# Twelve tables looked up instead of ten, and dot products that return from DRAM as diagonals

## The chip, the cores and the metric

One core of a Trainium2 chip runs the whole program. The metric is the device time of one execution in microseconds (us), and the lower the better. Engines are named as the profile names them: PE is TensorE's matmul side and PEld its weight loads, DVE is VectorE, ACT is ScalarE, POOL is GpSimd, SP is SyncE, which only issues DMAs here. A small q behind a name (SPq, ACTq, POOLq) is the engine's queue of instructions that issue DMAs.

## The reference

A recommendation tower. Every one of 2048 samples has 32 integer features; feature f picks a row of 128 floats from table f. 23 tables have 1000 or 1250 rows, the others 12500 or 125000. The 32 rows of a sample are multiplied with each other in all pairs, and the 496 dot products, with 16 dense values behind them, go through three layers.

```python
e = jnp.stack([tbl_0[ids[:, 0]], ..., tbl_31[ids[:, 31]]], axis=1)   # 2048 x 32 x 128
dot = jnp.einsum('bnd,bmd->bnm', e, e)
z = dot[:, iu, ju]                                # the 496 pairs above the diagonal
h = jnp.concatenate([z, dense_ctx], axis=1)       # 2048 x 512
h = jnp.maximum(h @ W_top1 + b_top1, 0.0)         # 512 -> 512
h = jnp.maximum(h @ W_top2 + b_top2, 0.0)         # 512 -> 256
y = h @ W_top3                                    # 256 -> 1
```

## The kernel before

The batch is cut into 8 blocks of 256 samples, each of two halves (tiles) of 128. Rows of the tables reach the chip in two ways.

**Gathered.** 22 features (`GATHERED`) are fetched by indirect DMAs from POOL, one DMA for each feature and half (L252), 128 rows of 512 bytes in each. They land with a sample on each partition, so PE transposes them ("turns" them) against an identity matrix, four features at a time into one PSUM bank of two (`turn`, `trans`, L593), and ACT copies the bank into `embT` (`move_turned`, L458). `gathered` has room for all 44 tiles of a block, and a group is gathered again as soon as its turn is done. The index columns are copied by DVE (`next_rows`, L315).

**Looked up.** The 10 smallest tables (`LOOKED`) lie in SBUF all the time, split into a rounded part `high` and a rest `low`, in chunks of 125 rows: 8 chunks a table, 10 for the one of 1250 rows, 82 in all. For each chunk DVE compares the indices of the 256 samples with the chunk's number (`make_onehot`, L307), and PE multiplies `high` and `low` with that one-hot matrix (`look_up`, L581), 164 matmuls of 256 columns in a block. Two features share a PSUM bank of two (`looked`), which ACT copies into `embT` (`move_looked`, L465). One-hots lie in a ring of three whole tables.

**Dots.** `embT` holds for each sample a 128x32 matrix. `dot` (L606) multiplies it with itself for the 128 samples of a half: 128 matmuls of 32 columns, each fp32 matmul two records in the trace. Sample s * 32 + t writes the 32x32 product to partitions 32s to 32s + 31 and slot t of `dots`, two PSUM banks. From there DVE (s = 0, 1) and ACT (s = 2, 3) pack the products into `pairs`, five planes of 128 rows, in rectangles that cover each pair once or more (`LAYOUT`, `move_dots`, L198): for each s ten copies in three steps, where a step waits for the one before, as later rectangles overwrite unneeded parts of earlier ones. The dense values go to the free rows of `pairs` by a DMA (L223).

**Layers.** `layer1` (L616) multiplies the five planes with `w1_sb` in 4 chunks of 128 outputs, `layer2` (L625) 4 planes in 2 chunks, `layer3` (L636) makes one column for each half. ACT adds the bias and clips (`relu`, L483). They run one block behind the dots.

The order of the work is written out by hand for each engine, and engines meet at semaphores. `main_part` is the order of PE: in block k the lookups with one turn after every second, then layer 1 of block k-1 with a turn after each chunk, `dot(k, 0)`, turns and layer 2, and then the first two lookups of block k+1, the last turns, layer 3 and `dot(k, 1)`. Blocks 1 to 6 are one loop (`Fori`) on each engine; block 0, before it, and block 7, behind it, are written out, and block 7 ends with half a block at a time. Ahead of block 0 the tables are loaded (L214), rounded by ACT (`round_high`, L440) and subtracted by DVE (`split_low`, L302), and one-hots are made between them. The indices of a block's lookups are loaded to all partitions by one DMA (`row_sb`, L229) and shifted by L328.

Of the kernel before, what the change touches and what calls it, by code (L numbers as in the profile page):

```python
# [5 lines left out]
F32 = mybir.dt.float32  # L25
F16 = mybir.dt.float16
F32R = mybir.dt.float32r
I32 = mybir.dt.int32
# [12 lines left out]


FIRST_TILE = slice(0, P)
SECOND_TILE = slice(P, BS)
GROUP = 4
LOOKED = (3, 4, 5, 7, 13, 19, 20, 21, 29, 0)
LOOKED_ROWS = (1000,) * 9 + (1250,)
RP = 125
CHUNKS = tuple(n // RP for n in LOOKED_ROWS)
MAX_CHUNKS = max(CHUNKS)  # L50
GATHERED = tuple(f for f in range(FEATS) if f not in LOOKED)
ORDER = GATHERED + LOOKED
NG = len(GATHERED)
NL = len(LOOKED)
RING = 3
RAW = 3
FIRST_TURNS = 4
GROUPS = -(-NG // GROUP)
EARLY_ONEHOTS = RING + 4
CHUNK_AT = [sum(CHUNKS[:j]) for j in range(NL + 1)]  # L60

SLOT_CHUNKS = [max(CHUNKS[j::RING]) for j in range(RING)]
SLOT_AT = [sum(SLOT_CHUNKS[:j]) for j in range(RING + 1)]

ALIKE = [(j, j + CHUNKS.count(CHUNKS[j])) for j in range(NL) if j == 0 or CHUNKS[j] != CHUNKS[j - 1]]
assert NL % 2 == 0
LOOKED_BANKS = NL // 2
QUADS = 4
QT = P // QUADS
PLANES = 5  # L70
# [3 lines left out]
LAYOUT = (  # L74
# [3 lines left out]
)  # L78
UNDER = len(LAYOUT) - 1

DENSE_ROW = 25
DENSE_PLANE = 2
DENSE_PLANES = PLANES - DENSE_PLANE
# [4 lines left out]
SECOND_TURNS = C1 - (GROUPS - FIRST_TURNS)  # L88
assert SECOND_TURNS + 4 == GROUPS
# [3 lines left out]
def group(g):  # L93

    return range(g * GROUP, min((g + 1) * GROUP, NG))


def turns_after_lookup(j):

    return [j // 2] if j % 2 == 1 and j // 2 < FIRST_TURNS else []  # L100


def turns_after_chunk(c):

    return ((0, FIRST_TURNS + c),) if FIRST_TURNS + c < GROUPS else ((1, FIRST_TURNS + c - GROUPS),)


def build(nc, ids, lookup_ids, lookup_counts, row_counts, first_rows, tables, dense, eye, w1, b1, w2, b2, w3, out):
    with ExitStack() as ctx:
# [12 lines left out]
        rows = [sb(f"rows{h}", [P, FEATS], I32) for h in range(2)]  # L122
        gathered = sb("gathered", [P, 2, NG, P])
# [3 lines left out]
        lookup_rows = nc.dram_tensor("lookup_rows", (BLOCKS, NL * BS), F16).ap()  # L127
        row_sb = sb("row_sb", [P, NL, BS], F16)
        first_rows_sb = sb("first_rows_sb", [P, len(ALIKE)])
        onehot = sb("onehot", [P, SLOT_AT[RING], BS], F32R)  # L130
        high = sb("high", [P, CHUNK_AT[NL] * P], F32R)
        low = sb("low", [P, CHUNK_AT[NL] * P], F32R)
        embT = sb("embT", [P, BS, FEATS])
        pairs = sb("pairs", [P, PLANES, BS])

# [3 lines left out]
        eye_sb = sb("eye_sb", [P, P])  # L139
        w1_place = sb("w1_place", [P, RAW * MAX_CHUNKS * P])  # L140
        w1_sb = w1_place[:, 0:PLANES * H1].rearrange("p (r n) -> p r n", r=PLANES)

        raw = w1_place[0:RP].rearrange("p (s n) -> p s n", s=RAW)
        w2_sb = sb("w2_sb", [P, C1, H2])
        w3_sb = sb("w3_sb", [P, C2])
        b1_sb = sb("b1_sb", [P, C1])
        b2_sb = sb("b2_sb", [P, C2])
        h1T = sb("h1T", [P, C1, BS])
        h2T = sb("h2T", [P, C2, BS])
        y_sb = sb("y_sb", [P, TILES])  # L150

        dots = pb("dots", [P, QT, FEATS])
        trans = [pb(f"trans{k}", [P, GROUP, P]) for k in range(2)]
        hidden = [pb(f"hidden{k}", [P, H1]) for k in range(2)]
        looked = [pb(f"looked{k}", [P, 2, BS]) for k in range(2)]
        y_ps = hidden[0][:, BS:BS + BLOCK_TILES]
        last_y_ps = looked[0][:, 0, 0:BLOCK_TILES]

# [4 lines left out]
        rows_ready = sem("rows_ready")  # L163
# [9 lines left out]
        lookups = sem("lookups")  # L173
        looked_free = sem("looked_free")
        admitted = sem("admitted")
        eye_loaded = sem("eye_loaded")
# [607 lines left out]
```

## Time and profile before

| | us |
|---|---|
| median of three runs | 515.24 |
| lowest, highest of them | 514.03, 517.47 |
| profiled execution: span, first to last instruction | 508.8 |
| PE busy in it | 402.7 |
| POOL busy | 347.7 |
| DVE busy | 314.8 |
| ACT busy | 300.0 |

No time beside its span is given for the profiled execution. The median of the runs lies 6.4 us over the span; that is what lies around the instructions. Busy time is what an engine's instructions took, and idle time is only of interest where the end waits for it. In a merged row of the timeline or of the chain "x36" counts the instructions.

### The profile page before, as it was taken

Reading aid. Unit: us, or ns where it says so; the run is one execution under the profiler, and the core shown is the slowest. Engines: PE = TensorE matmul, PEld = TensorE weight load, DVE = VectorE, ACT = ScalarE, POOL = GpSimd, SP = SyncE. Lnnn points to the kernel's source line nnn. Section 1 sums busy time; section 2 is a strip of 40 time slices with the busy share of each in tenths; the row PEclk is TensorE's granted clock in tenths of the full one; section 3 lists DMA queues with packets and bytes.
Section 4 is the critical chain, followed back from the end, with each engine's and each line's share of the span. In section 5 each row is a group of like instructions: output and inputs, shape, how many; then the busy total and the mean of one; then the engine's idle time right before and its main releaser. Section 6 shows DMA issues by size and latency. Waiting matters only on the chain.

```text
span 508.8 us, 15692 instructions
## 1 busy us (share of the span) xinstructions
PE 402.7 (79%) x6328; PEld 369.5 (73%) x6328; DVE 314.8 (62%) x1056; ACT 300.0 (59%) x541; POOL 347.7 (68%) x356
## 2 busy tenths in 40 slices
PE   0297368897799969898779969898679969797547
PEld 0297268786689859797779858797679859796547
DVE  5596757857296466955486475955486484913380
ACT  3254566657295484746484484756485493846782
POOL 4777777777777777777777777777777777771000
PEclk9999969899789978899598988899798988899878
DMA  7766311221113111131113111131113111110000
GB/s 202 192 188 207 123 53 55 74 83 56 54 53 98 53 55 53 46 103 53 52 52 103 52 53 52 52 103 53 52 52 103 52 53 52 54 53 20 1 2 2
DMA packets 15822, 36.46 MB, mean 72 GB/s; under 512 B 7162, under 2 KB 7450, under 8 KB 15668
## 3 DMA queue, kind: packets, MB, share of 16 engines
q0 software_dynamic: 11264, 23.09, 15.9%
q1 hardware_dynamic: 3764, 12.20, 7.6%
q10 hardware_dynamic: 768, 0.80, 0.6%
q8 instruction: 19, 0.31, 0.3%
q14 instruction: 7, 0.06, 0.0%
HBM read 36.01 MB, written 0.05 MB: 71 GB/s over the span
## 4 chain that ended last, share of the span: by engine, by line
PE 51%; ACT 28%; issue 10%; DVE 7%; DMA 3%; SPq 1%; ACTq 0%; DVEq 0%
ACT pairs L198 21%; PE looked L581 18%; PE hidden L616 13%; PE dots L606 11%; DVE onehot L307 5%; PE trans L593 4%; ACT embT L458 4%; PE hidden L636 2%; DMA w_place<-tbl 2%; ACT embT L465 1%; DMA row_sb<-lookup_rows 1%; DVE low L302 1%; DVE pairs L198 1%; PE hidden L625 1%; ACT h2T L483 1%
## 5 line engine op out<-in xcount | busy, mean ns | idle before, releaser
L252 POOL DMA_INDIRECT gathered<-tbl,rows x352 | 347.5, 987 | 112.3 <-issue 103.6
L581 PE MATMUL looked<-onehot,high 125*128 125x256 f32 x656 | 184.1, 314 | 26.9 <-DVE onehot L307 24.4
L198 DVE COPY pairs<-dots 32x160 f32<-32x160 f32 (+7 forms) x340 | 138.5, 407 | 70.4 <-PE dots L606 64.5
L581 PE MATMUL looked<-onehot,low 125*128 125x256 f32 x656 | 177.5, 304 | 0.0
L307 DVE TENSOR_SCALAR onehot<-row_sb 125x256 fp32r<-125x256 f16 x656 | 149.4, 301 | 26.9 <-PE looked L581 25.6
L581 PEld LDWEIGHTS looked<-onehot,high 125*128 125x128 f32 x656 | 140.9, 215 | 30.2 <-issue 28.6
L198 ACT COPY pairs<-dots 32x160 f32<-32x160 f32 (+7 forms) x340 | 139.5, 410 | 34.4 <-PE dots L606 29.1
L581 PEld LDWEIGHTS looked<-onehot,low 125*128 125x128 f32 x656 | 140.7, 214 | 0.2
L593 PE MATMUL trans<-eye_sb,gathered 128*128 128x128 f32 x352 | 61.9, 301 | 54.5 <-ACT embT L458 52.8
L458 ACT COPY embT<-trans 128x512 f32<-128x512 f32 x96 | 95.7, 1003 | 12.9 <-PE trans L593 12.6
L465 ACT COPY embT<-looked 128x512 f32<-128x512 f32 x40 | 44.1, 1102 | 95.5 <-PE dots L606 48.2
L593 PEld LDWEIGHTS trans<-eye_sb,gathered 128*128 128x128 f32 x352 | 45.3, 155 | 62.8 <-ACT embT L458 38.1
L616 PE MATMUL hidden<-pairs,w_place 128*128 128x256 f32 (+1 forms) x360 | 77.7, 368 | 0.0
L616 PEld LDWEIGHTS hidden<-pairs,w_place 128*128 128x128 f32 x360 | 63.4, 202 | 5.9
L606 PE MATMUL dots<-embT 128*32 128x32 f32 x4096 | 55.7, 202 | 14.5 <-issue 10.8
L606 PEld LDWEIGHTS dots<-embT 128*32 128x32 f32 x4096 | 46.3, 111 | 24.8 <-issue 22.5
L483 ACT ACTIVATE h1T<-hidden,b_sb 128x256 f32<-128x256 f32 (+1 forms) x36 | 16.1, 450 | 37.8 <-PE hidden L616 37.8
L625 PE MATMUL hidden<-h1T,w_sb 128*128 128x256 f32 (+1 forms) x144 | 32.5, 375 | 5.4 <-ACT h1T L483 5.4
L328 DVE TENSOR_SCALAR row_sb<-row_sb,first_rows_sb 128x2304 f16<-128x2304 f16 (+1 forms) x16 | 8.4, 569 | 37.3 <-DMA row_sb<-lookup_rows 37.3
L625 PEld LDWEIGHTS hidden<-h1T,w_sb 128*128 128x128 f32 x144 | 25.5, 206 | 8.1 <-ACT h1T L483 5.6
L440 ACT CAST high<-w_place 125x1024 fp32r<-125x1024 f32 (+1 forms) x10 | 10.7, 1070 | 17.8 <-DMA w_place<-tbl 17.8
L636 PEld LDWEIGHTS hidden<-w_sb,h2T 128*128 128x128 f32 x48 | 10.7, 327 | 4.5 <-ACT h2T L483 4.5
(21 smaller groups left out, 45.9 us busy)
## 6 DMA issues: line engine op xcount, KB each, us to landing
gathered<-tbl,rows POOLq DMA_INDIRECT x352, 2.5
row_sb<-lookup_rows SPq DMA_DIRECT2D x7, 640.0 KB
w_place<-tbl SPq DMA_DIRECT2D x9, 448.0 KB
w_place<-w SPq DMA_DIRECT2D x1, 1280.0 KB
row_sb<-lookup_rows ACTq DMA_DIRECT2D x1, 640.0 KB
w_place<-tbl SPq DMA_DIRECT2D x1, 560.0 KB
w_sb<-w SPq DMA_DIRECT2D x1, 512.0 KB
w_place<-tbl SPq DMA_DIRECT2D x9, 52.0 KB
```

Source lines behind the costliest of these rows:

```text
L198: inst = copy(pairs[32 * c:32 * c + n, 0:cols, first + t0:first + t1].rearrange("p r t -> p t r"), dots[32 * s:32 * s + n, t0:t1, m:m + cols])
L252: nc.gpsimd.indirect_dma_start(out=gathered[:, h, g, :], out_offset=None, in_=tables[f], in_offset=bass.IndirectOffsetOnAxis(ap=rows[h][:, ...
L307: inst = nc.vector.tensor_scalar(onehot[0:RP, SLOT_AT[j % RING] + c, :], row_sb[0:RP, j, :], float(c), None, ALU.is_equal)
L458: nc.scalar.copy(embT[:, h * P:(h + 1) * P, places[0]:places[-1] + 1].rearrange("p b f -> p f b"), trans[g % 2][:, 0:len(places), :]).then ...
L465: nc.scalar.copy(embT[:, :, NG + j - 1:NG + j + 1].rearrange("p b f -> p f b"), looked[j // 2 % 2][:]).then_inc(looked_free, 1)
L483: nc.scalar.activation(dst[:, c, cols], hidden[u % 2][:, cols], ACT.Relu, bias=bias[:, c:c + 1]).then_inc(relu_done, 1)
L581: inst = nc.tensor.matmul(looked[bank][:, half, :], part[0:RP, at:at + P], onehot[0:RP, SLOT_AT[j % RING] + c, :], start=(c == 0 and part ...
L593: inst = nc.tensor.transpose(trans[g % 2][:, j, :], gathered[:, h, place, :], eye_sb[:])
L606: inst = nc.tensor.matmul(dots[32 * s:32 * s + 32, t, :], e, e, start=True, stop=True)
L616: inst = nc.tensor.matmul(hidden[c % 2][:, cols], w1_sb[:, r, c * P:(c + 1) * P], pairs[:, r, cols], start=(r == 0), stop=(r == PLANES - 1))
L625: inst = nc.tensor.matmul(hidden[c % 2][:, cols], w2_sb[:, r, c * P:(c + 1) * P], h1T[:, r, cols], start=(r == 0), stop=(r == C1 - 1))
L636: inst = nc.tensor.matmul(y[:, h:h + 1], h2T[:, r, h * P:(h + 1) * P], w3_sb[:, r:r + 1], start=(r == 0), stop=(r == C2 - 1))
```

## The change

- `LOOKED` gets the tables 8 and 11, of 1250 rows: 102 chunks instead of 82, 204 matmuls a block, and 20 features are gathered, in 5 groups of 4.
- One-hots are made for two tables at once, up to four chunks a unit, in a ring of three units (14 units a block); a unit has one semaphore step.
- `gathered` is a ring of 6 groups (24 tiles) instead of 44 tiles; POOL takes its indices from `rows_all` itself, and DVE's copies of index columns (L315) are gone.
- `trans` is one bank, so each turn waits for the copy of the turn before; `looked` has three banks.
- ACT copies slots 0 to 15 of `dots` (one bank) and DVE slots 16 to 31, all 128 partitions at once, into `dots_sb`. SP stores `dots_sb` to DRAM (4 DMAs a half), and reads it back in 16 "slabs" a block, each DMA 32 rows of 8 pieces of 128 bytes. Slab d holds the dot products of features n and n + d + 1, a diagonal. They fill four planes without a gap; the dense values lie behind the dots in DRAM and come along as row 31.
- Layer 1 has four planes instead of five.
- Everything is unrolled: no `Fori` on any engine.
- The order on PE, ACT and DVE is written anew.

```diff
-LOOKED = (3, 4, 5, 7, 13, 19, 20, 21, 29, 0)
+LOOKED = (3, 4, 5, 7, 13, 19, 20, 21, 29, 0, 8, 11)
+BANKS = 3
+EARLY = 2
+UNIT = 4
+RING = 3
+SLOTS = 6
+PLANES = SLABS * FEATS // P        # 16 * 32 / 128
...
-        trans = [pb(f"trans{k}", [P, GROUP, P]) for k in range(2)]
-        looked = [pb(f"looked{k}", [P, 2, BS]) for k in range(2)]
+        trans = pb("trans", [P, GROUP, P])
+        looked = [pb(f"looked{n}", [P, 2, BS]) for n in range(BANKS)]
...
-        def move_dots(copy, h, s, step, t0=0, t1=QT):
-            first = h * P + s * QT
-            for c, n, m, cols in step:
-                inst = copy(pairs[32 * c:32 * c + n, 0:cols, first + t0:first + t1].rearrange("p r t -> p t r"),
-                            dots[32 * s:32 * s + n, t0:t1, m:m + cols])
+        def store_dots(queue, k, h, quads):
+            queue.wait_ge(moved_act, half_no(k, h) + 1)
+            queue.wait_ge(moved_dve, half_no(k, h) + 1)
+            for s in quads:
+                at = half_no(k, h) * QUADS + s
+                queue.dma_start(spread[at:at + 1, 0:DOTS].rearrange("o (n x) -> (o n) x", n=FEATS),
+                                dots_sb[32 * s:32 * s + 32, :, :].rearrange("p m t -> p (m t)")
+                                ).then_inc(dots_stored, DMA)
+        def load_slabs(queue, k, h0, halves, slabs, loaded):
+            for d in slabs:
+                rows = 32 * (d % 4)
+                src = bass.AP(tensor=spread.tensor, offset=half_no(k, h0) * QUADS * QUAD + (d + 1) * QT,
+                              ap=[[ROW + QT, FEATS], [QUAD, halves * QUADS], [1, QT]])
+                queue.dma_start(pairs[rows:rows + 32, d // 4, h0 * P:(h0 + halves) * P].rearrange(
+                    "p (q t) -> p q t", t=QT), src).then_inc(loaded, DMA)
...  (SP)
+            for k in range(BLOCKS):
+                if k > 0:
+                    store_dots(sp, k - 1, 1, range(QUADS))
+                    sp.wait_ge(dots_stored, half_no(k, 0) * QUADS * DMA)
+                    if k > 1:
+                        sp.wait_ge(layer_out, (C1 + C2) * (k - 2) + C1)
+                    load_slabs(sp, k - 1, 0, 2, range(SLABS), pairs_loaded[0])
+                if k < LAST:
+                    load_rows(k + 1)
+                store_dots(sp, k, 0, range(QUADS))
...  (DVE)
+            def move_dots(k, h):
+                dve.wait_ge(dotted, half_no(k, h) + 1)
+                dve.wait_ge(dots_stored, half_no(k, h) * QUADS * DMA)
+                nc.vector.tensor_copy(dots_sb[:, :, QT // 2:QT].rearrange("p m t -> p t m"),
+                                      dots[:, QT // 2:QT, :]).then_inc(moved_dve, 1)
...
+            for k in range(1, BLOCKS):
+                for i in range(EARLY, LOOKUPS):
+                    make_onehots(k, i)
+                if k < LAST:
+                    shift_rows(k + 1)
+                    move_dots(k, 0)
+                    make_onehots(k + 1, 0)
+                    make_onehots(k + 1, 1)
+                    move_results(k - 1, y_ps, y_sb[:, 2 * (k - 1):2 * k])
...
+                move_dots(k, 1)
...  (ACT)
+            for k in range(1, BLOCKS):
+                for i in range(EARLY):
+                    move_looked(k, i, 1)
+                for i in range(EARLY, LOOKUPS):
+                    for h in range(2):
+                        move_looked(k, i, h)
+                    move_turned(k, 0, i - EARLY)
+                move_turned(k, 0, GROUPS - 1)
+                move_dots(k, 0)
+                relu(k - 1, 0)
...
+                move_turned(k, 1, 4)
+                move_dots(k, 1)
...  (PE)
             def turn(k, h, g):
-                pe.wait_ge(trans_free, 2 * GROUPS * k + (GROUPS * h + g + 1))
+                n = turn_no(k, h, g)
+                pe.wait_ge(got[n % SLOTS], GROUP * DMA * (n // SLOTS + 1))
+                if n > 0:
+                    pe.wait_ge(trans_free, n)
...
+            for k in range(1, BLOCKS):
+                for i in range(EARLY, LOOKUPS):
+                    look_up(k, i)
+                    turn(k, 0, i - EARLY)
+                turn(k, 0, GROUPS - 1)
+                dot(k, 0)
+                pe.wait_ge(pairs_loaded[0], SLABS * DMA * k)
...
+                layer1(k - 1, 0)
+                layer1(k - 1, 1)
+                turn(k, 1, 0)
+                layer1(k - 1, 2)
+                layer1(k - 1, 3)
+                turn(k, 1, 1)
+                if k < LAST:
+                    look_up(k + 1, 0)
+                turn(k, 1, 2)
+                layer2(k - 1, 0)
+                layer2(k - 1, 1)
+                turn(k, 1, 3)
+                if k < LAST:
+                    look_up(k + 1, 1)
+                layer3(k - 1, range(2))
+                if k == LAST:
+                    pe.wait_ge(pairs_loaded[0], SLABS * DMA * BLOCKS)
+                    pe.wait_ge(y_moved, LAST)
+                    for c in range(C1):
+                        layer1(LAST, c, HALVES[0])
+                turn(k, 1, 4)
+                dot(k, 1)
```

## Rows read from the trace of the kernel before

**Rows 1.** The page: busy time by engine (part 1), two groups (part 5)
```profile
PE 402.7 (79%) x6328; PEld 369.5 (73%) x6328; DVE 314.8 (62%) x1056; ACT 300.0 (59%) x541; POOL 347.7 (68%) x356
...
L252 POOL DMA_INDIRECT gathered<-tbl,rows x352 | 347.5, 987 | 112.3 <-issue 103.6
```

**Rows 2.** Stretches: length, PE, PEld, DVE, ACT, POOL busy (count), PEclk, DMA share, GB/s
```profile
312.50:370.50 58.00, 49.84 (x784) 45.55 (x784) 37.14 (x127) 35.72 (x63) 44.11 (x46) 0.91 0.21 63
...
428.40:508.80 80.40, 60.14 (x871) 56.45 (x869) 38.28 (x125) 51.21 (x115) 24.25 (x26) 0.89 0.08 23
```

**Rows 3.** Waits: who waited for whom, us in total, times, longest
```profile
PE trans L593 <- ACT embT L458: 52.8, 16, 9.0
...
POOL gathered L252 <- PE trans L593: 2.7, 9, 0.3
```

**Rows 4.** Timeline of PE: start us, us, what, idle before it and releaser
```profile
323.53 0.66 PE L593 MATMUL trans<-eye_sb,gathered 128*128 128x128 f32 x4 [2.01 <-ACT embT L458]
...
344.92 3.90 PE L606 MATMUL dots<-embT 128*32 128x32 f32 x256
...
349.24 1.89 PE L625 MATMUL hidden<-h1T,w_sb 128*128 128x256 f32 x8
...
359.47 0.47 PE L593 MATMUL trans<-eye_sb,gathered 128*128 128x128 f32 x1 [4.25 <-ACT embT L458]
```

**Rows 5.** Chain of waits, one block and the end: start us, us, what
```profile
324.49 5.57 PE looked L581 x32
330.06 0.44 PE trans L593 x4
330.50 4.32 PE looked L581 x36
334.82 2.16 PE hidden L616 x10
...
360.93 1.87 PE hidden L636 x8
...
363.33 3.09 PE looked L581 x16
...
478.74 0.79 PE looked L636 x8
```

**Rows 6.** Groups by shape: shapes, count, busy us, mean ns, idle before
```profile
L458 ACT COPY embT<-trans 128x512 f32<-128x512 f32 x80 | 86.2, 1082 | 1.1 <-PE trans L593 0.8
...
L198 DVE COPY pairs<-dots 32x160 f32<-32x160 f32 x90 | 40.2, 447 | 63.2 <-PE dots L606 62.0
...
L458 ACT COPY embT<-trans 128x256 f32<-128x256 f32 x16 | 9.7, 606 | 11.8 <-PE trans L593 11.8
```

**Rows 7.** Chain of waits over block 0: start us, us, what
```profile
20.44 5.49 DVE onehot L307 x24
25.93 1.13 DVE low L302
```

**Rows 8.** Stretches as in rows 2: clock of the lookups after a wait
```profile
325.50:327.50 2.00, 2.00 (x11) 2.00 (x10) 2.00 (x11) 1.64 (x2) 1.70 (x2) 0.50 0.23 64
```

**Rows 9.** Stretches of single dots (L606): us, PE and PEld busy, PEclk, DMA, GB/s
```profile
344.92:348.75 3.83, 3.46 (x256) 2.88 (x256) 1.00 0.18 51
460.71:465.47 4.76, 2.48 (x256) 2.33 (x256) 1.00 0.06 17
52.02:57.57 5.55, 3.44 (x256) 2.86 (x256) 1.00 0.44 152
```

**Rows 10.** The page: DMA queues and issues (parts 3 and 6), and SP's issues
```profile
q0 software_dynamic: 11264, 23.09, 15.9%
...
q8 instruction: 19, 0.31, 0.3%
...
y<-y_sb SPq DMA_DIRECT2D x1, 8.0 KB, 1.5
...
L214 SPq DMA_DIRECT2D w_place<-tbl x20: 312/402/673, 1.7 to 36.1; - x20
```

More of the change, by code:

```diff
@@ L478, in relu, with move_dots @@
+            def move_dots(k, h):
+                act.wait_ge(half_dotted, half_no(k, h) + 1)
+                act.wait_ge(dots_stored, half_no(k, h) * QUADS * DMA)
+                nc.scalar.copy(dots_sb[:, :, 0:QT // 2].rearrange("p m t -> p t m"),
+                               dots[:, 0:QT // 2, :]).then_inc(moved_act, 1)
             def relu(rnd, u, cols=slice(0, BS)):
@@ new lines, in _ @@
+            round_high(2)
+            round_high(3)
+            for i in range(LOOKUPS):
+                for j in (2 * i + 4, 2 * i + 5):
+                    if j < NL:
+                        round_high(j)
+                move_looked(0, i, 0)
+                move_looked(0, i, 1)
+                if i > 0:
+                    move_turned(0, 0, i - 1)
+            move_dots(0, 0)
+            act.wait_ge(weights_loaded, 5 * DMA)
+            move_turned(0, 1, 0)
+            move_turned(0, 1, 1)
@@ L698, in _ @@
[L698 to L706 removed]
+                turn(k, 1, 3)
+                if k < LAST:
+                    look_up(k + 1, 1)
[5 more added lines that the diff above has]
+                        layer1(LAST, c, HALVES[0])
@@ L714, in _, with slab_rows @@
-            layer3(LAST, BLOCKS + 1, last_y_ps)
-def pair_rows():
+                layer2(LAST + 1, c, HALVES[1])
+            layer3(LAST + 1, (1,))
+def slab_rows():
     import numpy as np
-    lies = {}
-    for step in LAYOUT:
-        for c, n, m, cols in step:
-            for row in range(n):
-                for r in range(cols):
-                    lies[32 * c + row, r] = (row, m + r)
-    where = {f: n for n, f in enumerate(ORDER)}
-    first = {}
-    for at, pair in lies.items():
-        first.setdefault(frozenset(pair), at)
-    place = np.full((P, PLANES), -1)
+    where = {}
@@ L733, in pair_rows @@
         for b in range(a + 1, FEATS):
-            place[first[frozenset((where[a], where[b]))]] = at
+            where[frozenset((a, b))] = at
             at += 1
-    for i in range(DENSE):
-        place[96 + DENSE_ROW + i // DENSE_PLANES, DENSE_PLANE + i % DENSE_PLANES] = at + i
-    return place
+    rows = np.zeros((P, PLANES), np.int64)
+    for d in range(SLABS):
+        for n in range(FEATS):
+            m = n + d + 1
+            if n == FEATS - 1:
+                row = at + d
+            else:
+                a, b = (n, m) if m < FEATS else (n + 1, m - FEATS)
+                row = where[frozenset((ORDER[a], ORDER[b]))]
+            rows[32 * (d % 4) + n, d // 4] = row
+    assert len(set(rows.flatten())) == P * PLANES
+    return rows
 def kernel(**inputs):
```

578 lines of the change are left out of this document (217 added, 361 removed), and 3 rows, old and new, of the table LAYOUT.

## The prediction, as written before the change was run

> **What bounds the kernel now.** I read the busy times first. PE is busy 402.7 of 508.8 us, and POOL's 347.7 us hide that it hardly ever rests: before nearly every gather it shows only 0.3 us of issue, 103.6 us in all [rows 1]. A gather thus costs POOL 0.987 + 0.30 = 1.29 us, and 44 of them 56.6 us a block. Cut at the ends of the second dots, the span is 80.8 us of start, six blocks of 57.9 us on average, and 80.4 us of end [rows 2]. So PE's order and POOL stand almost level. Which leads? The waits say that POOL waited for a turn 9 times and 2.7 us in all, while PE's turns waited 52.8 us for ACT's copies [rows 3]. PE leads, and what holds it up is ACT, which packs dots (L198) while two turns wait: 2.01 us and 4.25 us in one block [rows 4].
>
> Priced by pace, PE's block before is: 164 lookups at 4.32/36 = 0.12 us, 19.7; turns 10 x 0.44 and two short ones, 4.8; layer 1, 4 x 2.16 = 8.6; layer 2, 2 x 1.75 = 3.5 (1.89 less 0.16 of overlap); layer 3, 0.8; dots 2 x 3.9 = 7.8 [rows 4, 5]. That is 45.2. Waits add 7.2 (the two above and three of 0.3). After a wait the granted clock is 0.50, which is the 1.2 GHz level [rows 8]: 32 lookups take 5.57 us instead of 3.84, layer 3 takes 1.87 instead of 0.79, 16 lookups 3.09 instead of 1.92 [rows 5]. With the turns between, that is 4.7. Together 57.1 of 57.9, so the pricing can be trusted to about 1 us.
>
> **The change, part by part, for one block.**
>
> POOL: 40 gathers x 1.29 = 51.5 us. The ring of 6 groups lets POOL run 31 us ahead. POOL stops being near the bound.
>
> PE's work: 204 lookups x 0.12 = 24.5 (+4.8); 10 turns x 0.44 = 4.4; layer 1 with four of five planes 6.9 (-1.7); layer 2 3.5; layer 3 0.8; dots 7.8. Sum 47.9, that is +2.7.
>
> ACT loses its packing, 20 copies of up to 0.45 us a half [rows 6], for one copy of 512 elements. Copies of 512 and of 256 elements into a strided tile take 1.08 and 0.61 us, 1.85 ns an element, and 160 elements take DVE 0.45 [rows 6], the same slope. The dots copy writes with a stride too: 1.1 us each on ACT and DVE (0.6 if the stride cost nothing). So both old waits go, and their clock losses. But the new order makes three waits of its own.
>
> (A) Ahead of `dot(k, 0)`. After the last lookup PE has turn 3 and turn 4 back to back with one `trans` bank. ACT must first copy the last looked bank in two pieces (2 x 0.46), then turn 3 (1.05); then PE turns 4 (0.65), ACT copies (1.05), and the dots may start. That is 3.8 us after the lookup, where 0.6 would be work: 3.2 us of wait.
>
> (B) Ahead of `dot(k, 1)`: turn 4 and its copy, 1.25 us of wait.
>
> (C) Behind `dot(k, 1)`. DVE's list has `move_dots(k, 1)` ahead of the one-hots of pair 2, so the next lookup waits for the dots' end, DVE's copy (1.1), and a whole unit of four one-hots of 512. 256 elements take 5.49/24 = 0.23 us [rows 7]; 512 cost between 0.35 (part of it fixed) and 0.46. I take 0.37, so 1.5 a unit, and 0.2 for two semaphores: 2.8 us (2.2 to 3.1). DVE then keeps up: 1.5 to 1.8 a unit against PE's 1.92.
>
> (Clock) Wait C is between the two old ones, whose losses were 1.7 and 2.7: 2.0. Wait A is two pieces of 1.5 and 1.1 us before dots, between nothing and 1.7: 0.8. Wait B, shorter than all that cost something: 0.3. Sum 3.1 (1.7 to 5).
>
> (Fetch) Blocks 1 to 6 were a loop, and only now is each block fresh code. A dot in a repeated iteration takes 3.83 us. In code that runs once the same 256 records take 4.76 or 5.55 us, with a hole of some 2 us in the middle that the chain calls issue, at full clock and with hardly a DMA in one of them [rows 9]. The six dots in fresh code take 4.0 to 5.6, in the mean 4.9, those of the loop's later rounds 3.95. The queue that carries instructions moved 0.31 MB in all [rows 10], for a program of which three blocks are written out and not eight. So +0.9 a dot, 1.8 a block, for the five repeated iterations; block 1 paid half of it already. Lookups in fresh code show no such hole.
>
> The Trainium skill (Runtime: NRT & Kernel Launch, "Instruction fetch mechanics") says the opposite: sequential fetch crosses a 16 KiB boundary mostly hidden, and a taken branch is what stalls, so unrolling is preferred. By it this term would be 0 and the time 10 us less. The trace disagrees with it in the dots, where a record takes some 8 ns, and so I keep 1.8.
>
> Sum: 47.9 + 3.2 + 1.25 + 2.8 + 3.1 + 1.8 = 60.0 us a block, against 57.9.
>
> SP: the slabs. Dots end, copy 1.1, four stores and their landing about 4.5, sixteen issues of 0.4 us [rows 10], and the pieces. A block has 16 x 32 x 8 = 4096 pieces of 128 bytes, 256 an engine. A gathered row of 512 bytes costs an engine 0.159 x 16 x 508.8 / 45056 = 29 ns [rows 10]; at that price 7.4 us, beside the issues. Slabs land about 15 us after the dots. Layer 1 wants them after C, 140 lookups (16.8), turns, A and the first dot: about 32 us. Hidden, with 17 us in hand. That cover is gone at 256 x 95 ns. The row load behind it (640 to 768 KB) has until the eleventh us after `dot(k, 0)`, and is hidden as well. DVE's `shift_rows` waits for it ahead of `move_dots(k, 0)`, but nothing on PE asks for either before that.
>
> Start: two more tables, two more pieces of `low` and wider one-hots put DVE's chain about 4 us later, as two low parts of 1.13 and 20 chunks show [rows 7]. One fewer wait than before in the second half of block 0 (the longest wait of a turn, 9.0 us, lies there [rows 3]) gives it back. 81 us. End: 32.6 us to the end of `dot(7, 0)` (C and clock 4.8, lookups 16.8, turns 2.2, A and clock 4.0, dot 4.8), 16 for the half block's slabs, 5 for its layer 1, 1.6 for the last turn, 4.5 for the dot, 9.5 to copy, store and load the last slabs on two queues, and 11 for the last layers, where 10.2 stood before. Sum 80.2; I add 2 for cold clock between them: 82.
>
> 81 + 6 x 60 + 82 = 523 against a span of 508.8. The runs' median is 6.4 above the span, so 529 us beside 515.24.
>
> The Trainium skill (DMA: Bandwidth & Descriptors, "Specifications") gives 512 bytes as the least for line rate, below which the engines read, modify and write. If this doubled a piece's price, the steady blocks would not change and the end would be some 7 us longer, 536 us. The nearest row, 8 rows of 64 bytes an engine landed in 1.5 us [rows 10], can't tell.
>
> **The rivals.**
>
> *Faster: the balance works.* POOL's 51.5 and PE's 47.9 set the pace, since waits A to C stay short enough to keep the clock high, and fetch hides in them: instructions can be fetched while PE waits. A block is then 53 to 56 us, the total 81 + 6 x 54 + 80 = 485, 491 us. For it: ACT and DVE both lose 9 us a half, the largest share of the chain. Against: A, B and C follow from the order in the code and from measured copies. It decides if A + B + C and clock come below 6 us instead of 10.3. Chance 0.15.
>
> *Level.* DVE's copy at 0.6 us, wait A with no clock loss, fetch half hidden: a block 57 to 58, 81 + 345 + 81 = 507, 513 us. Chance 0.17.
>
> *Slabs late.* A piece costs over 95 ns, PE waits in front of layer 1 in each block. An upper bound is 1.5 us / 8 = 190 ns: 24 us a block, near 690 us; at 110 ns 4 us a block, 555 us. Chance 0.07.
>
> *Heavier holes.* Each dot loses 1.7 us as the first one did, each wait costs the full clock loss: 64 us a block, 553 us. Chance 0.09.
>
> **How the numbers follow.** The forecast has 0.52: 529 us, from 521 (58.5 a block) to 541 (62). The range from 509 to 556 leaves out the faster rival and most of the late slabs. One per cent, 5 us, is what a measurement can tell from no change. Faster 0.15, same 0.17, slower 0.68.
>
> **What would show it.** Right: in each steady block three gaps on PE, about 1.5 + 1.1 before `dot(k, 0)` released by `embT`, 1.2 before `dot(k, 1)`, 2.8 before lookups released by `onehot`; dots copies of 1.1 us; issue holes in most dots; a longer instruction queue, near 0.85 MB; POOL waiting for turns for some 8 us a block; layer 1 without a wait for `pairs`. Wrong: a period under 57 us, POOL without waits, layer 1 waiting for a DMA, or dots copies near 2 us, which would lengthen C.

## The result and the profile after

The changed kernel takes 541.06 us (median of 4, 537.40 to 543.79), the kernel before 515.75 us (median of 4, 514.03 to 517.47). The ratio is 1.050 with a 95% interval of 1.044 to 1.056: 5% slower. The forecast was 529 us with a range from 509 to 556.

First the page of the changed kernel: the span, busy times by engine, the queue that carries instructions (packets, MB, share), and the group of gathers.

```profile
span 541.7 us, 14710 instructions
...
PE 419.9 (78%) x6544; PEld 392.1 (72%) x6544; DVE 190.6 (35%) x478; ACT 185.8 (34%) x259; POOL 335.9 (62%) x324
...
q8 instruction: 51, 0.84, 0.7%
...
L252 POOL DMA_INDIRECT gathered<-tbl,rows_all x320 | 335.7, 1049 | 152.6 <-issue 92.5
```

Against [rows 1]: DVE gave up 124 us of busy time and ACT 114 us, which is what the whole-bank copies and the slabs were to do, and POOL 12 us. PE's busy time grew by 17 us. The time went up all the same, so relief on three engines bought nothing. The queue of instructions carries 51 packets where it carried 19 [rows 10].

Next the waits of the changed kernel: who waited for whom, total us, times, longest.

```profile
POOL gathered L252 <- PE trans L487: 55.8, 16, 8.3
...
PE looked L474 <- DVE onehot L307: 42.3, 9, 23.4
...
PE hidden L511 <- DMA pairs<-spread: 2.2, 1, 2.2
```

POOL, which before had waited 2.7 us for turns [rows 3], waits 55.8 us: it has 8 us to spare in a block, and PE sets the pace. Twelve tables did move the balance; the room stays unused. Layer 1 waited for its slabs once, in the last block, for 2.2 us. So the new way of the dots through DRAM isn't what costs.

Now the stretches, with the columns of [rows 2]: a middle block (cut at the ends of the second dots), the end, and two short ones after waits.

```profile
274.50:335.70 61.20, 51.99 (x812) 48.56 (x812) 21.49 (x57) 21.40 (x30) 42.10 (x41) 0.89 0.33 83
...
458.60:541.70 83.10, 58.62 (x852) 54.48 (x852) 16.20 (x42) 24.36 (x40) 20.67 (x18) 0.88 0.22 47
...
429.50:431.50 2.00, 2.00 (x5) 1.64 (x6) 1.94 (x4) 0.00 (x0) 1.39 (x3) 0.50 0.19 47
400.00:402.50 2.50, 2.50 (x12) 2.50 (x13) 2.49 (x8) 0.00 (x0) 2.50 (x1) 0.50 0.61 164
```

Blocks 1 to 6 together are 370.2 us, 61.7 each, where 57.9 stood before. The start is 88.4 us and the end 83.1. The block has three gaps, and the chain of one block (start us, us, what) shows where:

```profile
397.51 1.05 DVE dots_sb L315
398.56 1.26 DVE onehot L307 x4
...
399.96 6.33 PE looked L474 x32
406.29 0.44 PE trans L487 x4
406.73 3.83 PE looked L474 x32
...
420.57 1.01 ACT embT L377 x2
421.58 0.88 ACT embT L369
...
422.60 0.63 PE trans L487 x4
423.23 1.15 issue
...
427.70 1.23 issue
...
429.43 5.15 PE hidden L511 x16
...
435.01 3.46 PE hidden L511 x16
...
452.18 1.15 issue
```

Read it from the top. When the dots end, the chain goes through DVE: 1.05 us of copy, 1.26 us of four one-hots, and only then the next lookup. Its 32 matmuls take 6.33 us; the next 32, one turn later, take 3.83. The clock explains it: 0.50 granted between 400.0 and 402.5, the 1.2 GHz level, after PE had stood still for 2.5 us by this chain (2.8 by its own timeline, where the dots end a little sooner). At 420.57 PE waits for ACT's copies ahead of turn 4, at 423.23 for another ahead of the dots (the chain calls it issue; the copy of turn 4 fills it), at 427.70 comes a hole inside the dots, and then layer 1 takes 5.15 us for what takes 3.46 next time, again at 0.50 (429.5 to 431.5). At 452.18 is the wait before the second dots.

Last, SP's queue in a middle block (start us, us, what):

```profile
340.73 7.72 SPq L189 DMA_DIRECT2D pairs<-spread  x16
```

Sixteen slabs are issued in 7.7 us, and the last piece landed 1.8 us behind the last issue, 14.5 us after the dots' end. In the seven blocks with such a load it is 14 to 17 us. A piece of 128 bytes kept its DMA engine for 13 ns (median of 32768).

### The profile page after: what moved, and what is told of

Same layout as the page of the kernel before. It is cut to its first block, busy times and chain, and to the rows that moved or that the text cites. A ratio compares the mean times of both kernels' runs of the same rounds, so it can differ in the third digit from the quotient of the medians.

```text
span 541.7 us, 14710 instructions
## 1 busy us (share of the span) xinstructions
PE 419.9 (78%) x6544; PEld 392.1 (72%) x6544; DVE 190.6 (35%) x478; ACT 185.8 (34%) x259; POOL 335.9 (62%) x324
## 4 chain that ended last, share of the span: by engine, by line
PE 72%; issue 10%; DMA 6%; DVE 6%; ACT 4%; SPq 2%; ACTq 1%
PE looked L474 37%; PE hidden L511 13%; PE dots L501 11%; PE trans L487 6%; PE hidden L518 4%; DVE onehot L307 3%; DMA place<-tbl 3%; ACT embT L369 2%; DVE dots_sb L315 2%; DMA row_sb<-lookup_rows 2%; ACT embT L377 2%; SPq L189 1%; PE hidden L526 1%; DVE low L288 1%; DMA lookup_rows<-lookup_row 1%
## 5 line engine op out<-in xcount | busy, mean ns | idle before, releaser
L252 POOL DMA_INDIRECT gathered<-tbl,rows_all x320 | 335.7, 1049 | 152.6 <-issue 92.5
L474 PE MATMUL looked<-onehot,high 125*128 125x256 f32 x816 | 221.2, 306 | 42.3 <-DVE onehot L307 42.3
L474 PE MATMUL looked<-onehot,low 125*128 125x256 f32 x816 | 216.1, 300 | 0.0
L474 PEld LDWEIGHTS looked<-onehot,high 125*128 125x128 f32 x816 | 171.7, 210 | 43.3 <-issue 43.3
L307 DVE TENSOR_SCALAR onehot<-row_sb 125x512 fp32r<-125x512 f16 (+1 forms) x416 | 147.6, 423 | 82.1 <-PE looked L474 82.1
L474 PEld LDWEIGHTS looked<-onehot,low 125*128 125x128 f32 x816 | 171.8, 210 | 0.0
L377 ACT COPY embT<-looked 128x256 f32<-128x256 f32 x96 | 53.1, 647 | 171.5 <-PE looked L474 154.4
L511 PE MATMUL hidden<-pairs,place 128*128 128x256 f32 (+1 forms) x288 | 70.7, 409 | 2.5 <-DMA pairs<-spread 2.2
L511 PEld LDWEIGHTS hidden<-pairs,place 128*128 128x128 f32 x288 | 57.8, 226 | 10.7 <-DMA pairs<-spread 2.3
L315 DVE COPY dots_sb<-dots 128x512 f32<-128x512 f32 x16 | 16.7, 1042 | 128.6 <-PE dots L501 82.7
L518 PE MATMUL hidden<-place 128*128 128x256 f32 (+1 forms) x144 | 29.4, 357 | 0.5 <-ACT place L392 0.5
```

The costliest lines, as they stand in the source:

```text
L252: nc.gpsimd.indirect_dma_start(out=gathered[:, n % SLOTS, j, :], out_offset=None, in_=tables[f], in_offset=bass.IndirectOffsetOnAxis(ap=ro ...
L307: inst = nc.vector.tensor_scalar(onehot[0:RP, n % RING * UNIT + slot, j0 - 2 * i:2, :], row_sb[0:RP, j0:j1, :], float(c), None, ALU.is_equal)
L315: nc.vector.tensor_copy(dots_sb[:, :, QT // 2:QT].rearrange("p m t -> p t m"), dots[:, QT // 2:QT, :]).then_inc(moved_dve, 1)
L377: inst = nc.scalar.copy(embT[:, HALVES[h], NG + 2 * i:NG + 2 * i + 2].rearrange("p b f -> p f b"), looked[lookup_no(k, i) % BANKS][:, :, H ...
L474: inst = nc.tensor.matmul(looked[n % BANKS][:, j - 2 * i, :], part[0:RP, cols], onehot[0:RP, at % RING * UNIT + slot, j - 2 * i, :], start ...
L511: inst = nc.tensor.matmul(hidden[c % 2][:, cols], w1_sb[:, r, c * P:(c + 1) * P], pairs[:, r, cols], start=(r == 0), stop=(r == PLANES - 1))
```

## The experiments

My theory after the result: PE leads; three waits (A ahead of the first dots, B ahead of the second, C behind them) and the clock loss behind each, plus holes in dots of fresh code, make up the 60 us. Rivals: that the slabs or their traffic cost something after all, that the dots are slow for another reason than unrolled code, and that POOL or another engine would take the lead as soon as a wait went.

### Is it unrolling that slows the dots? The kernel before, PE's loop alone written out

```diff
-            with pe.Fori(1, LAST) as k:
+            for k in range(1, LAST):
```

> The kernel before with PE's loop over blocks 1 to 6 written out and nothing else changed. Theory (each dot in fresh code has a hole): the ten dots of blocks 2 to 6, which took 3.95 us each, take 4.9 to 5.2, the waits of 0.3 at the loop's end go; 9 to 13 us more, ratio 1.018 to 1.025, and the instruction queue moves about 0.8 MB. Rival (a taken branch is what costs): 2 us less, ratio 0.996, no holes. Second rival (the holes fall into waits for ACT's packing): ratio 1.00 with holes.

523.81 us, ratio 1.014 (1.011 to 1.017) to the kernel before. The queue of instructions and two single dots (us, PE busy, PEld busy, clock, DMA, GB/s):

```profile
q8 instruction: 50, 0.82, 0.7%
...
293.50:298.30 4.80, 3.46 (x256) 2.82 (x256) 1.00 0.22 58
352.80:358.40 5.60, 3.48 (x256) 2.85 (x256) 1.00 0.25 61
```

The matmuls themselves cost 3.46 us of PE in both, as in the loop [rows 9], at full clock; most of the rest is a hole of 1.2 and 2.0 us. Eight of the ten dots of blocks 2 to 6 have one of 1 to 2 us, two have hardly any. Only PE's loop was unrolled, so it is shown that the holes come from code that runs once. That the instructions of a dot are then used up faster than they arrive is the reading that fits; the runs with large matmuls between the dots test it below. The price is 7.2 us by the ratio, under the 9 to 13 expected. The ten dots took 4.8 us in the mean where the loop had 3.9, 9 us together, and the idle 0.3 us behind each second dot, at the loop's turn, is gone, which gives back 2. The Trainium skill (Runtime: NRT & Kernel Launch, "Instruction fetch mechanics") has straight code cross a 16 KiB boundary mostly hidden and the taken branch stall; in this kernel the measurement goes the other way.

### Wait C: DVE's one-hots ahead of its dots copy

```diff
+            make_onehots(1, EARLY)
             move_dots(0, 1)
...
-                for i in range(EARLY, LOOKUPS):
+                for i in range(EARLY + 1, LOOKUPS):
...
+                    make_onehots(k + 1, EARLY)
...
                 move_dots(k, 1)
```

> The changed kernel with DVE making the one-hots of pair 2 ahead of its copy of the second half's dots, so wait C goes. Theory: the wait of 2.8 us and the clock loss of 2.3 us behind each second dot go in seven blocks, 5.1 x 7 = 36 us less: about 505 us where the changed kernel had 541, ratio 0.98 to 0.99 to the kernel before. Rival (the clock falls anyway, since the dots' holes and the wait before them cause it): 2.8 x 7 = 20 us less, ratio 1.01. Rival (POOL's 51.5 us a block takes over): not below 53 us a block, so the same number as the first, with POOL without waits.

507.97 us, ratio 0.981 (0.975 to 0.987). By the two ratios (1.050 for the changed kernel) that is 36 us less, by the medians 33, for an order in one engine's list. The wait stood behind the second dots of blocks 0 to 6, seven times, so that is 4.7 to 5.1 us each: the wait itself (2.6 in the mean) and the clock loss behind it (2.2 in the mean, as the section on the prediction adds up) cover it. From here on the change is worth something: the same work as in the slow kernel, about 2% faster than before. The chain of this kernel, in a block where a hole falls late in the dots:

```profile
318.60 1.93 issue
320.52 1.01 PE dots L503 x49
321.53 5.34 PE looked L476 x32
```

The wait is gone, yet in this block the lookups take 5.34 us, behind a hole of 1.93 us in the dots; in the next they take 4.4. So a hole costs clock too. (The traced execution took 514.03 us, the longest of the four, so no sum is made from it.)

### Slabs: a second, identical read of all slabs into DRAM

```diff
+        again = nc.dram_tensor("again", (BLOCKS, P, PLANES, BS), F32).ap()
...
+                    load_slabs(sp, k - 1, 0, 2, range(SLABS), again_loaded, again[k])
```

> The changed kernel; each full block's 16 slabs are first read once more, by the same pieces, into a scratch tensor in DRAM. Theory (slabs are hidden with some 17 us in hand): the steady blocks keep their 61.6 us and the whole stays within 1% of the changed kernel, ratio 1.045 to 1.06. Rival (slabs are nearly late, or crowd the instruction fetch and the gathers): layer 1 waits for pairs, or dots take over 5.5 us; 5 us a block or more, ratio over 1.10.

545.23 us, ratio 1.058 (1.053 to 1.063), some 4 us more than the changed kernel for twice the slabs of seven blocks; the two intervals overlap. The rival that slabs set the pace falls: blocks 1 to 6 took 370.8 us in this trace and 370.2 in that of the changed kernel. Where the 4 us lie is not shown. The first dots of blocks 1 to 7 took 6.1 us on average instead of 5.7, with holes of up to 2.4 us.

The row load of 768 KB now starts 1 to 3 us ahead of the first dots instead of 7. That it crowds out the instructions is a guess: with the load beside them the first dots took 6.1 us in block 4 and 4.9 in block 5, and the hole of 2.4 us lies in block 7, which has no such load. A later run tried it and could not tell.

### Wait A: turns 3 and 4 inside the last lookup

```diff
-            def look_up(k, i):
+            def look_up(k, i, turns=()):
...
+                    if u < len(turns):
+                        turn(k, 0, turns[u])
...
-                    look_up(k, i)
-                    turn(k, 0, i - EARLY)
-                turn(k, 0, GROUPS - 1)
+                    look_up(k, i, (3, 4) if i == LOOKUPS - 1 else ())
+                    if i < LOOKUPS - 1:
+                        turn(k, 0, i - EARLY)
```

> The changed kernel with the last two turns of the first half moved between the units of the last lookup, so wait A shrinks from 1.7 + 1.15 us to the copy of the looked bank, 1.0 us. Theory: 1.9 to 2.3 us a block from the wait, and the clock loss of 1.4 us in layer 1 behind the first dot goes too: 3.5 x 7 = 24 us less, ratio 1.005. Rival (that clock loss comes from the dot's own hole): 2 x 7 = 14 us less, ratio 1.023, layer 1's first two chunks still 4.9 us.

520.90 us, ratio 1.011 (1.007 to 1.015), 20 us less than the changed kernel, and its chain:

```profile
346.45 0.96 PE looked L477 x8
...
353.50 3.65 PE hidden L516 x16
```

The last lookup now ends 1.1 us before the dots start (347.41 to 348.55), where 3.8 us stood (420.55 to 424.38), and layer 1's first chunks take 3.65 us instead of 5.15, though a hole of 1.31 us still lies in the dots between. The same holds in six of the blocks 1 to 7; in block 4, behind a hole of 1.9 us, layer 1 was slow even so. So the clock loss in layer 1 belonged mostly to wait A, and I had sized it too small.

### Both at once

The edits against waits C and A in one kernel:

```diff
+                    make_onehots(k + 1, EARLY)
...
+                    look_up(k, i, (3, 4) if i == LOOKUPS - 1 else ())
```

> The changed kernel with both edits: one-hots of pair 2 ahead of DVE's dots copy, and the last two turns inside the last lookup. Theory (the waits are the price, and PE still leads): the single gains of 33 and 20 us add up, a block of 54 us, about 488 us, ratio 0.945. Rival (POOL takes over): POOL's 51.5 us is a floor, which a block of 54 us doesn't reach; if it binds earlier, since its gathers are longer beside wide one-hots (1.05 us), 55 to 56 us a block and a ratio of 0.96 to 0.97 with hardly a wait on POOL.

498.27 us, ratio 0.969 (0.963 to 0.974), where 0.945 was expected: 42 us less than the changed kernel, and the single gains add up to 56. Two of its blocks, the chain at the head of the slower one, and POOL's waits for turns:

```profile
244.00:303.30 59.30, 51.71 (x812) 48.15 (x812) 21.78 (x58) 21.64 (x30) 39.48 (x42) 0.88 0.34 86
303.30:356.30 53.00, 47.15 (x812) 44.32 (x812) 21.55 (x58) 21.72 (x30) 38.53 (x40) 1.00 0.37 95
...
245.95 1.74 issue
...
249.89 1.81 issue
...
251.96 5.50 PE looked L479 x32
...
POOL gathered L252 <- PE trans L494: 23.8, 10, 6.5
```

The ratio is the one that the rival "POOL takes over" named, but POOL still waited 23.8 us for turns, so it isn't POOL. The good block runs at clock 1.00 throughout and takes 53.0 us. The other has two holes of 1.8 us in one dot and its clock is 0.88 in the mean; it takes 59.3. Same code, same counts (812 matmuls): the 6 us between them are holes and what the clock loses behind them. In the whole trace the work behind the dots ran slow in six of fourteen places though both waits are gone, 9.7 us in all: most of the missing 14. What remains is to fill the holes.

### Large matmuls among the dots, finely mixed

One layer 1 matmul after each 16 of `dot(k, 0)`, one lookup matmul after each 4 of `dot(k, 1)`, so that instructions can arrive while a large one runs.

```diff
+                        if (QUADS * t + s) % every == every // 2:
+                            step = next(other, None)
...
+                dot(k, 0, layer1_steps(k - 1, (0, 1)), 16)
...
+                    dot(k, 1, look_up_steps(k + 1, EARLY), 4)
```

> As e5_both_waits, and in each full block the 128 dots of the first half have the 8 matmuls of layer 1's first two chunks between them (one after 16), and those of the second half the 32 lookups of the next block's pair 2 (one after 4). Theory (a dot's hole comes from instructions used up faster than they arrive): mixed with matmuls of 0.12 and 0.43 us the holes shrink, a dot with its companions takes 3.9 + 3.5 to 4.0 us instead of 5.2 + 3.5 to 3.9; 1.2 us a dot, 2.4 a block, up to 16 us less, ratio 0.92 to 0.93, where POOL may stop it at 51.5 to 54 us a block. Rival (the hole belongs to the dots' own places or to a wait that the profile doesn't show): no gain, ratio 0.945.

On top of it, turn 4 of the second half moved into the lookup of pair 1 (wait B):

```diff
-                    look_up(k + 1, 1)
+                    look_up(k + 1, 1, (4,), 1)
```

> As e6_dots_mixed, and the last turn of the second half lies between the units of the lookup before it, so wait B of 1.15 us goes. Theory: 1.2 us a block, 8 us less. Rival (POOL leads by now, 40 gathers at 1.05 + 0.3 = 1.35 us beside wide one-hots, 54 us): nothing, and POOL without waits.

On top of that, the low parts of the last two tables left out:

```diff
-                                for part in (high, low):
+                                for part in ((high, low) if i < LOOKUPS - 1 else (high,)):
```

> As e7_turn_earlier, with the 20 matmuls a block that add the low parts of the two last tables left out (2.4 us of PE's work). If PE leads: 2.4 x 8 = 19 us less than e7_turn_earlier. If POOL leads: the same time within 3 us, apart from block 0 (2 us).

All three theories missed. The mix took 585.96 us, ratio 1.141 (1.133 to 1.148); with turn 4 moved 588.60, 1.145 (1.140 to 1.151); and with fewer matmuls besides 586.01, 1.137 (1.132 to 1.143). Stretches (columns as before) and pieces of the chain from the mix:

```profile
320.00:324.70 4.70, 4.70 (x149) 2.88 (x152) 0.00 (x0) 1.32 (x3) 3.64 (x4) 1.00 0.24 59
346.00:367.00 21.00, 21.00 (x244) 13.28 (x243) 0.63 (x2) 1.04 (x1) 4.87 (x5) 0.50 0.08 20
...
319.96 0.63 PE hidden L524 x2
320.59 0.39 PE dots L512 x32
...
344.11 0.32 PE looked L540
344.43 0.20 PE dots L512 x8
```

There are no holes: PE is shown busy all the time. But a large matmul (two records) among the first dots takes 0.63 us and not 3.46/8 = 0.43, while the 32 small records behind it take 0.39 and not 3.83/8 = 0.48. So the change to the large size and back costs 0.1 us net at clock 1.00, eight times a dot, and takes back more than half of what the holes had cost: dots and two chunks last 8.3 us where the changed kernel had 5.3 + 3.5. In the second dots, with 64 changes, it costs more: one lookup matmul and eight small records take 0.52 us where 0.24 is their work. That alone makes 16 us of 8. Besides, after the first rounds the granted clock falls to 0.50 and stays there for 21 us although PE shows no pause, and the dots with their lookup last some 24 us. Why the clock stays low there is not settled. And under such conditions neither wait B nor 20 fewer matmuls a block changes the time, which says nothing of the better orders. POOL is no reason for it either: it waited 108 to 114 us for turns in the three.

### Large matmuls in the middle and at the end of the dots

Now few changes of size a dot instead of many: half of the dots (128 records), a whole layer 1 chunk or lookup unit, the other half, another unit. DVE makes one more unit of one-hots ahead of its copy.

```diff
+MIX = (QT // 2 - 1, QT - 1)
...
+                    make_onehots(k + 1, EARLY)
+                    make_onehots(k + 1, EARLY + 1, (0,))
...
+                    if t in MIX:
+                        step = next(other, None)
```

> As e5_both_waits; each dot is cut in two halves of 64 samples. Behind each half of the first dot stands one chunk of layer 1 (4 matmuls), behind each half of the second one unit of the next block's pair 2 (16 lookups). Only three changes between small and large matmuls a dot, where e6_dots_mixed had 16 and 64. Theory (instructions of a dot are used up faster than they arrive, and a change between the two sizes costs 0.2 us): the 1.7 to 1.9 us between the halves let instructions come in, the holes of 5.2 us dots shrink by 0.8 to 1.2 us, and blocks with two holes and a clock loss (59 us) become rare: 1.5 to 3 us a block, 10 to 20 us less than e5_both_waits, ratio 0.93 to 0.95. Rival (holes stay where they are whatever stands between): ratio 0.97, dots with the same holes.

480.30 us (6 runs, 474.15 to 482.32), ratio 0.933 (0.927 to 0.940). The same work, the same number of matmuls, and 18 us less than with the two waits gone alone. So the rival, that holes stay where they are whatever stands between, falls.

Then turn 4 moved as above, with ACT's copy of it ahead of its copy of the looked bank (wait B):

```diff
-                    look_up(k + 1, 1)
+                    look_up(k + 1, 1, (4,), 1)
```

> As e9_dots_halved, with the last turn of the second half between the units of the lookup before it (wait B of 1.15 us). If PE leads: 1.2 x 6 = 7 us less than e9_dots_halved. If POOL leads by then (40 gathers at 1.0 + 0.3 us = 52 us a block): under 2 us, and POOL without waits for turns.

464.96 us (464.56 to 465.67), ratio 0.902 (0.896 to 0.909): the fastest kernel of this study, 9.8% faster than the one before. Its chain around both dots, one wait and one group:

```profile
256.78 0.31 issue
...
257.65 1.92 PE hidden L527 x8
...
281.07 0.79 PE dots L514 x56
...
282.85 2.15 PE looked L542 x16
...
POOL gathered L253 <- PE trans L499: 0.9, 3, 0.3
...
L253 POOL DMA_INDIRECT gathered<-tbl,rows_all x320 | 324.0, 1013 | 101.7 <-issue 96.3
```

The hole shown is one of 0.31 us, the second dots start straight behind layer 3 (281.07), and 16 lookups in the middle take 2.15 us, near the 1.92 of full clock. Of the thirteen dots with large matmuls in them nine have no hole over 0.2 us, two have 0.3 and 0.5, and two still have 1.9; the three dots without have 0.9, 1.5 and 2.4. The gain over the kernel ahead of it, 15 us, is more than the 7 that wait B alone was worth, and the clock gives most of the rest: the first 16 lookups among the second dots took 2.1 to 3.4 us with wait B and 2.1 without it, 0.8 less in the mean. With the wait of 1.2 that is 2.0 us a block, and blocks 1 to 6 are 12.3 us shorter (306.5 against 318.8).

### Who leads now?

The fastest kernel with the low parts of the last two tables left out, 20 matmuls or 2.4 us of PE a block:

```diff
-                                for part in (high, low):
+                                for part in ((high, low) if i < LOOKUPS - 1 else (high,)):
```

> As e10_halved_turn_earlier, with the 20 matmuls a block that add the low parts of the two last tables left out (2.4 us of PE's work). If PE still leads there, at 50.6 us a block: 2.4 x 8 = 19 us less than e10_halved_turn_earlier, ratio 0.865. If POOL leads (40 gathers at 1.01 + 0.30 us = 52.5 us a block, waits for turns 0.9 us in all): at most 5 us less, from block 0 and the end, ratio 0.893 or more, and PE shows waits before turns instead.

465.43 us, ratio 0.908 (0.902 to 0.914): no gain from 2.4 us less of PE a block. So far that is what was expected if POOL leads, but the waits say something else. First the fastest kernel, then this one; the last two lines are of the fastest one, POOL's last gather for one of the last turns and that turn on PE:

```profile
PE trans L499 <- ACT embT L375: 6.0, 5, 2.1
...
PE trans L499 <- ACT embT L375: 14.0, 20, 1.7
...
420.23 0.94 POOL L253 DMA_INDIRECT gathered<-tbl,rows_all  x1 [0.30 <-issue]
...
424.47 0.60 PE L499 MATMUL trans<-eye_sb,gathered 128*128 128x128 f32 x4
```

PE waited for no gather in either kernel. With the 20 matmuls gone it waits for ACT's copies instead, 0.8 and 0.3 us ahead of two turns and 1.65 instead of 1.25 ahead of the first dots: 1.5 us a block more. The remaining 0.9 shows in blocks without a hole, which take 48.3 to 48.7 us instead of 49.3 to 49.4 in the fastest kernel, and longer first dots (7 us and more with their chunk in three of blocks 2 to 6, against one in the fastest kernel) eat it up.

Yet POOL is level by now. It waited for turns 0.9 us in all in the fastest kernel and 3.7 here, against 55.8 in the changed one, and is busy or issuing 324.0 + 96.3 = 420 us, with hardly a pause, until its last gather ends at 426.2 us in both. At 40 x 1.31 = 52.5 us a block it is slower than PE's 51.1 (mean of blocks 1 to 6), so PE uses up the lead that POOL gained in the start: between a group's last gather and its turn lie 13 to 24 us in block 0 and 3.3 us at the shortest in block 7, of which some 1.3 pass until the rows have landed. By these numbers I estimate that a faster PE would gain about 2 us at that place and then wait for POOL. That POOL leads outright is not shown.

### The row load after the dots' stores

In the halved kernel, SP's `load_rows(k + 1)` goes behind `store_dots(sp, k, 0, ...)`, so that it doesn't lie beside the first dots, and DVE's `shift_rows` behind its dots copy:

```diff
+                store_dots(sp, k, 0, range(QUADS))
                 if k < LAST:
                     load_rows(k + 1)
-                store_dots(sp, k, 0, range(QUADS))
```

> As e9_dots_halved, with the load of the next block's indices (768 KB in 4.4 us) issued behind the first dot's stores instead of some 6 us ahead of that dot. Theory (large loads crowd the fetch of instructions): the first dots lose their longer holes (5.5 us against 5.2 for the second dots), 0.3 to 1 us a block less, unless the one-hots behind it come late. Rival (no crowding): nothing, or slower where the first lookup waits for its one-hots.

533.48 us, ratio 1.037 (1.030 to 1.045), 53 us more than the halved kernel. The chain:

```profile
304.59 5.39 DMA row_sb<-lookup_rows
...
312.77 6.22 PE looked L483 x32
```

The load is late, the one-hots behind it are late, and the lookup starts about 11 us after the dots, at half clock. There is no room for that behind the dots, as the lookup of the next block's pair 0 follows two turns later. The question whether a large load crowds out instructions is left open by it, since the load's move made a wait of its own.

## Why the prediction came out as it did

The sign, the mechanism and the order of size were right; three terms were too small, the start, the holes and the clock, and the sum was 12 us short by the medians. By the profiled spans it is 541.7 against 523, 18.7 us: the start is 7.4 over, the six blocks 1.7 each and so 10 over, the end 1. Part of this didn't show in the time, since I took 6.4 us as lying around the span. The profiled executions since then lie about 1.8 to 2.1 us over their span; the rest of the 6.4 is that the profiled execution of before was shorter than the timed ones.

**Wait A, 3.2 us.** Held, at 2.8. From the last lookup to the dots 3.8 us pass, as forecast (420.55 to 424.38). But turn 3 and turn 4 both stand in there as work, 1.1 us, and the prediction took off 0.6. PE's idle time was 1.68 us, released by `embT`, and 1.15, which the copy of turn 4 fills.

**Wait B, 1.25 us.** Held: 1.15.

**Wait C, 2.8 us.** Held: 2.5 to 2.8 of idle time, 2.6 in the mean, of which 1.05 is the copy of the dots (1.1 forecast) and 1.26 to 1.34 the unit of four one-hots (1.5 forecast). In such a unit one-hots of 512 elements follow each other at 0.32 to 0.35 us, priced at 0.37. The cost of the whole wait is shown by the run that took it away.

**Clock, 3.1 us.** Too small: 3.6 in the mean, 4.2 in the block of the chain. There 32 lookups lose 6.33 - 3.83 = 2.5 us behind C (2.0 forecast), and layer 1 loses 5.15 - 3.46 = 1.7 behind A (0.8 forecast). Over blocks 1 to 6, from first start to the next turn's start, those lookups took 6.2 us where they take 3.9 without a wait or a hole ahead, and those two chunks 4.9 where they take 3.6 with A gone: 2.2 and 1.3. I had halved A's loss because its wait comes in two pieces with a turn between. Two idle pieces of 1.7 and 1.2 us with 0.6 us of work between, and the dots behind them, cost somewhat more than half of what one wait of 2.6 did. Wait B showed no loss of its own here (0.3 forecast), as C lies behind its dots; in the halved kernel it cost 0.8.

**Fetch, 1.8 us a block.** Too small as well: dots took 5.5 us in the mean over all sixteen instead of 4.9, two of them 7.4 and 7.7, and 5.3 in blocks 2 to 6. Over the 3.9 us of the work term that is 1.4 a dot, 2.8 a block where I had 1.8. That fresh code is what makes the holes is shown by unrolling the kernel before. The rival rule, by which the term is 0, is excluded in this kernel. (256 matmul records in 3.83 us are 15 ns each; the prediction's 8 ns counts their weight loads as well.)

**PE's work, 47.9 us.** Held by its parts: 32 lookups in 3.83 us, a turn 0.44, layer 1 twice 3.46, layer 2 3.46, layer 3 0.79. With the measured terms the sum is 47.9 + 2.8 + 1.15 + 2.6 + 3.6 + 2.8 = 60.9 us, against 61.4 in blocks 2 to 6. Block 1, with the dots of 7.7 us, took 63.3.

**POOL, 51.5 us, not in the lead.** Held as to the lead and the 8 us of waiting a block. The gather took 1.049 us and not 0.987, for a reason that stays open.

**Slabs, hidden.** Held: landed 14 to 17 us after the dots (15 forecast), no wait in blocks 1 to 6, and twice the slabs cost some 4 us in the whole run, if anything. A piece of 128 bytes took 13 ns of its engine, where the prediction priced it like a row of 512 bytes, 29 ns, and feared double that. So its 7 us more at the end don't show: the end took 83.1 instead of 82.

**Start, 81 us.** Missed by 7.4. Three pieces of the start: the changed kernel's lookups behind a wait for the tables and those behind its first dots, and the latter in the halved kernel (the one with large matmuls in the middle), whose start took 82.3 us:

```profile
46.07 6.02 PE looked L474 x36
...
70.16 5.59 PE looked L474 x32
...
65.77 3.85 PE looked L483 x32
```

The row load of 768 KB took 8.39 us, the tables arrived later than DVE wanted them, and lookups ran at half clock behind that wait (36 in 6.02 us, 4.32 at full clock). But the halved kernel, whose PE does the same in block 0, has that too, 6.04 us, and is only 1.3 over the 81. The difference lies in the first dots and behind them: 7.4 us with two holes (59.37 to 66.74) against 4.8, and then turns and lookups at half clock, 32 in 5.59 us against 3.85. So most of the miss is holes and their clock, the terms that were too small in the blocks as well, and it varies: the starts of the changed kernel and of the variants that leave PE's block 0 alone lie between 82.3 and 89.0 us. No experiment was made for the start.

The rival "level" had the dots copy at 0.6 us and no clock loss behind A; neither came. The rival "the balance works" was true of the idea, not of this order of it: once C, A, B and most of the holes were gone, the time was 0.902 of before.

## What to carry to other kernels

Price a wait by itself and by the clock that PE loses behind it; in this kernel the second was most of the first behind waits of 1.2 and 2.6 us (0.8 and 2.2), and half of it behind one of 2.8 in two pieces. Look through each engine's list for a copy whose input comes late and that stands ahead of work whose output is wanted at once: moving one such copy was worth 36 us of 541. Unrolling is not free for a dense run of very short matmuls; put a whole unit of large matmuls into its middle rather than single ones.

## What the runs showed of the hardware

- Straight code of 256 matmul records in 3.46 us has in most cases a hole of 1 to 2 us that the same code in a loop's later rounds has not. With a unit of large matmuls of 1.9 us in the middle nine of thirteen had none; two still had 1.9.
- Changing between 128x32 and 128-wide matmuls and back cost 0.1 us net for each layer 1 matmul put in and nearly 0.3 for each lookup matmul, at clock 1.00; with 64 such changes in a dot the granted clock stayed at 0.50 for 21 us while PE showed no pause.
- A hole in a dot can take the clock down as a wait for another engine does: 32 lookups behind it took 5.3 to 5.5 us and not 3.84.
- 4096 pieces of 128 bytes a block, 13 ns each on a DMA engine, cost PE nothing that shows; read twice, they cost some 4 us in the whole run, with intervals that overlap.
- A gather on POOL took 0.987 us before, 1.049 in the changed kernel and 1.013 in the fastest one, with DVE busy 62%, 35% and 42% of the span beside it. So it doesn't go with DVE's busy share in these three; the cause is open.
